# Zero matmuls of TensorE left out of layer 0 of a four-layer decoder, kept in layers 1 to 3

## The edit

A flag, false at the start, decides whether the two functions that issue zero matmuls issue any. It is set once layer 0's feed-forward function has been emitted, so all zero matmuls of layer 0 and of the loading ahead of it are left out, those in the norm behind the experts too, and all later ones stay. Nothing else is changed.

```diff
@@ class Core, __init__
         self.due = ()
+        self.fills = False
@@ class Core
     def fill(self, bank, n):
-        for _ in range(n):
+        for _ in range(n if self.fills else 0):
             self.nc.tensor.matmul(self.bank(bank), self.idle[:, 0:P], self.idle, start=True, stop=True)
 
     def fill_stage(self, block, n):
-        @block.tensor
-        def _(pe):
-            self.fill(6, n)
+        if self.fills:
+            @block.tensor
+            def _(pe):
+                self.fill(6, n)
@@ def network
             layer(core)
+            core.fills = core.fills or layer is l0_ffn
             if layer in until:
                 until[layer].close()
```

## What the kernel has to compute

```python
# attention: a recurrence over the tokens, two heads of 64
def step(S, xs):
    r_, w_, k_, v_, a_, b_ = xs
    sa = jnp.einsum('bhij,bhj->bhi', S, a_)
    S = S * w_[:, :, None, :] + sa[..., None] * b_[:, :, None, :] + v_[..., None] * k_[:, :, None, :]
    y = jnp.einsum('bhij,bhj->bhi', S, r_)
    return (S, y)
# cross-attention: softmax(q k^T / 8) v over 512 tokens and 154 context rows, norms on q and k
# ffn: softmax router, top 4 of 32 experts, each down(silu(gate x) * (up x)), and 4 shared ones
```

## The kernel as it stood

| | |
|---|---|
| time, median of 3 (lowest, highest) | 1410.31 us (1408.73, 1418.09) |
| profiled execution | 1412.01 us, span of its slowest core 1410.2 us |
| spans of cores 0 to 7 | 1407.4, 1410.2, 1376.4, 1372.0, 1393.2, 1388.8, 1378.9, 1387.3 us |
| mean granted TensorE clock, same order | 0.898, 0.895, 0.921, 0.920, 0.897, 0.903, 0.919, 0.916 |
| TensorE busy on core 1 | 1201.8 us (85%) |
| VectorE, ScalarE busy on core 1 | 816.7 us (58%), 731.1 us (52%) |
| zero matmuls on core 1 | 369, 105.0 us busy |
| of these in its first 340 us | 107, 33.77 us busy |

### Profiler output for the unedited kernel

The page is one execution under the profiler, slowest core; times in us unless marked ns, Lnnn a source line. Parts: engine busy times, 40 slices in busy tenths (PEclk is TensorE's granted clock), DMA queues, the critical chain, the costliest instruction groups (busy, mean ns, idle before and its releaser), DMA issues. The chain is left out here.

```text
span 1410.2 us, 31772 instructions; the slowest of 8 cores (1372.0 to 1410.2 us)
## 1 busy us (share of the span) xinstructions
PE 1201.8 (85%) x12293; PEld 817.4 (58%) x12293; DVE 816.7 (58%) x1944; ACT 731.1 (52%) x1426; POOL 286.1 (20%) x221
## 2 busy tenths in 40 slices
PE   6898898998798967899898998999765889889887
PEld 2696574665455524566666666667643446537563
DVE  3542333554794446687677878786356975434432
ACT  3220432112786635677676767777345867425342
POOL 1230000000000034454454555444000000020000
PEclk9895887888899978999999999999866999989987
DMA  2100009200200032535334443433049605000000
GB/s 62 12 1 1 2 0 276 63 1 23 68 1 1 1 86 72 155 92 145 97 98 139 111 127 87 108 92 92 1 134 266 199 2 157 28 1 1 1 1 3
DMA packets 53234, 98.93 MB, mean 70 GB/s; under 512 B 9555, under 2 KB 27725, under 8 KB 51773
## 3 DMA queue, kind: packets, MB, share of 16 engines
q1 hardware_dynamic: 51629, 95.25, 24.4%
q10 hardware_dynamic: 1456, 1.65, 0.5%
HBM read 73.09 MB, written 23.79 MB: 69 GB/s over the span
## 5 line engine op out<-in xcount | busy, mean ns | idle before, releaser
L1556 PE MATMUL ps<-work,prob 128*128 128x128 f32 (+1 forms) x768 | 122.8, 286 | 27.0 <-ACT prob L1596 12.0
L1556 PEld LDWEIGHTS ps<-work,prob 128*128 128x128 f32 (+1 forms) x768 | 96.5, 149 | 68.4 <-ACT prob L1596 36.1
L2304 POOL TENSOR_TENSOR rows<-rows,sined 128x1024 f32<-128x1024 f32 x48 | 113.1, 2357 | 86.1 <-DVE sined L2202 86.1
L225 ACT ACT_TABLE_LOAD x80 | 102.6, 1283 | 32.2 <-PEq L147 30.9
L1931 PE MATMUL ps<-Wqkv,shifted 128*128 128x512 f32 x192 | 97.4, 631 | 22.8 <-DVE sined L2202 19.0
L213 PE MATMUL ps<-idle 128*128 128x512 bf16 x369 | 105.0, 417 | 8.4 <-PEq L147 8.4
L1620 DVE TENSOR_REDUCE top<-ps 128x1 f32<-128x512 f32 (+1 forms) x128 | 72.6, 581 | 50.2 <-PE ps L1547 50.0
L2299 POOL TENSOR_TENSOR rows<-rows,lengths 128x1024 f32<-128x1024 f32 x48 | 91.1, 1901 | 13.8 <-DVE lengths L2176 12.1
L1596 ACT ACTIVATE prob<-ps,top 128x154 f32<-128x154 f32 (+1 forms) x192 | 83.1, 496 | 5.4 <-DVE top L1620 4.6
L2200 DVE TENSOR_TENSOR rows<-ps,table 128x1024 f32<-128x1024 f32 x48 | 58.8, 1225 | 34.0 <-ACT square L2092 34.0
L1528 ACT COPY turned<-ps 128x512 f32<-128x512 f32 (+1 forms) x104 | 60.1, 580 | 20.2 <-PE ps L1556 19.9
(11 more groups left out here) (547 smaller groups left out, 2663.0 us busy)
## 6 DMA issues: line engine op xcount, KB each, us to landing
by_window<-values_of_tokens SPq DMA_DIRECT2D x48, 512.0 KB
values_of_tokens<-values SPq DMA_DIRECT2D x24, 512.0 KB, 4.0
Wqkv<-in_L_ffn_Wqkv SPq DMA_DIRECT2D x6, 1536.0 KB, 10.7
window<-relative SPq DMA_DIRECT2D x16, 512.0 KB, 9.0
relative<-shared SPq DMA_DIRECT2D x12, 576.0 KB, 9.6
Wo<-in_L_ffn_Wo SPq DMA_DIRECT2D x6, 512.0 KB, 8.1
gate<-in_L_ffn_gate SPq DMA_DIRECT2D x9, 256.0 KB, 8.0
up<-in_L_ffn_up SPq DMA_DIRECT2D x9, 256.0 KB, 8.2
```

The costliest lines, as they stand in the source:

```text
L225: self.nc.scalar.activation(self.spare[:, self.tables - 1:self.tables], self.const["cols"][:, 0:1], func)
L1556: mm = nc.tensor.transpose(turned_at(i)[:, g, k, :], prob[:, i % PR, g, a:a + m], core.const["ident"])
L2304: nc.gpsimd.tensor_tensor(a, a, sined[:, kind, :], ALU.add).then_inc(added, 1)
```

## Expected

Layer 0 was taken as bound by TensorE and the chain between engines around it. 4 + 8 + 2 - 3 = 11 us slower at most, taken as 8 us, gave 1418 us, 1398 to 1432 in 8 cases of 10.

## Measured

New time over old: 1.0124, so slower.

| | before | changed |
|---|---|---|
| median | 1414.27 us (15 executions) | 1425.69 us (15 executions) |
| ratio, 95% interval | | 1.0124 (1.0084 to 1.0163) |
| profiled execution, span of its slowest core | 1412.01 us, 1410.2 us | 1424.38 us, 1422.6 us |
| spans of cores 0 to 7 | 1407.4, 1410.2, 1376.4, 1372.0, 1393.2, 1388.8, 1378.9, 1387.3 | 1410.0, 1420.0, 1422.6, 1410.6, 1413.2, 1419.9, 1390.1, 1404.0 |

The changed kernel is 1.24% slower by the ratio, about 17.5 us on 1414.27 us; the medians of the table lie 11.4 us apart.

A forecast was written before the change was run, and what follows sets the result against it.

The forecast's parts named there:

- the tails: Layer 0, ends of zero matmuls that outlast the wait they fill: removing them was given 3 us of gain.
- First place: Layer 0, 44 to 60 us, short stages and then 64 matmul instructions: lost clock was to add 4 us.
- Second place: Layer 0, 132 to 168 us, norms and projections behind the scan: pieces too short to warm the clock, 8 us added.
- Third place: Layer 0, the head of the attention and the norm behind it: may add 2 us.
- the discount: Layer 0, whole sum: 8 us taken from at most 11 us, as the clock won't be low throughout.
- The other side: Experts on core 1: if its denser start brings on their 0.80 clock and that goes away, about 1392 us; faster by over 1%: 0.12.

## Review

### Why the prediction was right, and which of its terms were off

The forecast was 1418 us, 8 us more, within 1398 to 1432 us; it came to 1425.69 us, 1.24% slower, about 17.5 us by the ratio and 11.4 us by the medians. The direction and the mechanism, the clock that TensorE loses in layer 0, held; two terms were mis-sized, and the size came out larger than forecast. Slower by over 1% had been given a chance of 0.30, within 1% of 0.58. Of the 7.7 us between 1418 and 1425.69 us, 4 are the kernel before, whose median went from 1410.31 us over three executions to 1414.27 us over 15.

**The main cause is TensorE's clock in layer 0.** Without the zero matmuls it stands at 0.50 of full speed in 28 to 44 us and in 132 to 168 us of core 1, where it stood at 0.79 and 0.88, and the experts start 13.8 us later, at 219.3 instead of 205.5 us (medians of eight cores). That it is the clock, and not the place of those instructions in the queue, is shown by the kernel that kept every one of them but with 32 columns in place of 512: the clock was 0.50 there too, the experts started at 219.1 us, and it took 1404.85 us where the kernel before took 1392.24 us on the same chip (ratio 1.01, 1.0074 to 1.0126). On the one core of its trace whose clock came back for part of 132 to 168 us, 0.71 in place of 0.50, the experts started at 214.6 us. As it has all instructions of the kernel before, it is the cleanest measure of what the clock costs, with whatever the tails of the zero matmuls cost taken off: 12.6 us.

**First place, 44 to 60 us, a few short stages and then 64 matmul instructions: forecast 4 us, measured 3.4 us.** From the output gate to the inverse it takes 64.2 - 43.2 = 21.0 us instead of 17.6 us. The forecast's 4 us were an estimate of the author's that no run shows as such; the runs show these 3.4 us in their place. The dense run of 64 matmul instructions brings the clock back itself: on core 1 it takes 8.82 us instead of 7.41 us, at 0.50 in 52 to 54 us, 0.77 in 54 to 56 us and 1.00 in 56 to 60 us. From the start of the inverse to the scan's result both kernels take 76.5 us.

**Second place, 132 to 168 us, the norms and projections behind the scan: forecast 8 us, measured 7.5 us** from the scan's result to the head norms. The reading that these short pieces don't warm the clock was right (0.50 to 0.57 on the eight cores). With the zero matmuls put back only behind the scan, the clock here was 0.88 again on seven of eight cores and the experts started at 210.1 us; put back only ahead of it, at 213.4 us. That both places come so near their forecasts is in part luck: the same two differences between traces of the two kernels on a second chip are 5.2 and 4.8 us, while the experts start 14 us later there too.

**Third place, the head of the attention and the norm behind it: forecast 2 us, measured 13.8 - 11.2 = 2.6 us.**

**The step that failed first: the tails.** The forecast gave back 3 us for zero matmuls that outlast the wait they fill, an estimate of the author's from the 0.6 us of the 24. No such gain shows. The output gate, behind three long runs, starts 0.2 us earlier without them, where two traces of the kernel before alone differ by 0.9 us (43.4 and 42.5 us). On core 1, where the 24 ended at 43.43 us and VectorE at 42.85 us, VectorE ends at 42.28 us in the changed kernel and the gate starts at 43.25 us: the tail of 0.6 us is gone, but 0.97 us pass from VectorE's end to the gate's first matmul, where 0.42 us passed from the end of the 24. Tails further on can't be told from the clock; what was measured at the other places is what is left with them taken off.

**The step that failed second: the discount.** From a sum of 11 us the forecast took 8, as the clock would not be low throughout. It was, in the second place: 0.50 in 132 to 168 us on core 1. 3.4 + 7.5 + 2.6 us, and the 0.5 us between the head norms and the scores, less 0.2 us, are the 13.8 us. They are the forecast's own 4 + 8 + 2 us without the 3 us of the tails and without the discount of 3 us.

**The other side, that the denser start of core 1 brings on its clock of 0.81 in the experts and that this goes away, with 1392 us:** it did not on the chip of the result, where six cores of the changed kernel run the experts at about 0.8, against two before. But it was more than an idea. On another chip the kernel before had a core above 1400 us in 17 of 19 executions, and a trace with two cores at 0.81 from the cross-attention on, and the changed kernel's trace had none; there the two took 1408.03 and 1404.68 us, ratio 1.0035 (0.9988 to 1.0081). The 14 us were lost by the start of the experts as elsewhere, and were hidden in the whole by what the slowest core of the kernel before lost to the 0.81. Whether the zero matmuls bring it on is open: minutes later, on the same chip, the kernel before had a core above 1400 us in only two of 12 executions.

**What is not accounted for.** The 13.8 us are of the median core up to the experts, the 17.5 us of the slowest core to the end. In the two executions with a trace the slowest are core 1 before, at 0.81 already in the cross-attention, and core 2 changed: their experts start at 211.8 and 218.7 us, only 6.9 us apart, and they end 12.4 us apart. How the 17.5 us divide is not shown.

Nor do the parts add up at the end. With the early or the late zero matmuls alone put back the kernel took 11.8 and 10.3 us more than before, though the experts started only 7.9 and 4.6 us later; by the whole, one half alone gives back 0.8 or 2.3 of the 12.6 us. The traces show the place of the difference, if not its cause. A stretch of layer 1's feed-forward takes 45.5 us on every core of the kernel before and of the one with narrow zero matmuls, but 51.2 and 51.9 us (medians) with one half put back, as TensorE pauses for 1.2 to 3.4 us inside a run of like matmuls and its clock falls behind the pause on seven of eight cores (to a mean of 0.50 to 0.71 over 4 us). In the changed kernel it takes 46.4 us, in single cores up to 51.3 us, with pauses at other matmuls of the same stretch. Leaving instructions out in layer 0 thus moves pauses about in layer 1, on top of the clock. Why TensorE pauses was not shown: a transfer of 16 KB on the queue that the profile names instruction starts in each of the two longest of the pauses (3.35 and 3.27 us), but the kernel before has such transfers in the stretch without a pause (core 2, at about 569, 573 and 584 us), and no experiment was made on it.

### What to carry to other kernels

Zero matmuls in a wait are to be judged by the granted clock of the real matmuls behind them, and not by their own busy time: 33.8 us of them in the first 340 us cost nothing on the path that could be told from scatter, and held 14 us. Look for stages where TensorE works in pieces of about 1 us between waits, as in the norms here, where a pair of 0.6 us each time keeps up what a long run has brought; the 64 matmul instructions in 8.8 us ahead of the inverse brought the clock back by themselves (0.50 in 52 to 54 us, 1.00 in 56 to 60 us). On eight cores compare a mark inside the program core by core, since the slowest core's whole can hide 14 us behind another disturbance of the clock. And test such a change with the number of instructions kept, as the narrow zero matmuls do, since leaving them out moved pauses in a later layer here: with half of them left out a stretch of it took 51.2 and 51.9 us instead of 45.5 us, half as much as the effect.

### What the runs showed of the hardware

- With the number of instructions kept, the clock went with the columns that TensorE worked through: 109 zero matmuls with 32 columns in layer 0 left it at 0.50 or 0.51 in 132 to 168 us on seven of eight cores and at 0.71 on the eighth; the kernel before, whose zero matmuls have 512, had 0.86 to 0.91 there.
- A busy TensorE was not always at full clock. In the scan (104 to 128 us) it is busy for 23.62 of 24 us on core 1 of the kernel before, with matmuls of 64 columns, and the clock is 0.50 to 0.53 on every core of every trace.
- Matmuls of one run, with nothing to wait for that the profile shows, paused for up to 3.43 us (core 1 of the kernel before), and the place of such a pause differed with what instructions stand ahead. In the three traces with all 369 zero matmuls, wide or narrow, it is behind 121 instructions of layer 1's second run of 128 (0.65 to 3.43 us), in the two of the changed kernel behind 102 of the same run (0.74 to 3.19 us), and in the third run behind 96 with the early half put back (0.53 to 3.27 us) and behind 87 with the late half (0.33 to 3.35 us).
- There is a third value of the clock, 0.81 for 150 us and more (168 to 332 us on core 2 of the kernel before, the trace beside the changed kernel's second one): the experts took 121 to 123 us on a core at 0.81 and 103 to 105 us on one at 1.00 but for their start. In the kernel before it came on two cores at a time, 0 and 1, or 2 and 3, while the other two of the same die were at 1.00 in 230 to 300 us, with the same work; in the changed kernel on the chip of the result it was on six, all of the first die and two of the second.
